# Sixteen looked-up fields instead of fourteen, inner pairs moved inside the last step, rows turned earlier

## The diff under test

Two fields join the groups of three, so that four groups of four fields are looked up; four gathers for each of two fields leave each of the four blocks (416 to 384). Which row quarter of the bank a field's lookup uses is now its place in the group, and ScalarE copies it by `look_pieces`. The inner pairs of the last step stand fifth in it. Rows are turned by a table of leads, 0 to 5 projections ahead, in place of 2 (first block) or 3. The ring of products has 5 slots in place of 6. At the start the zeroing of `W1` on ScalarE moves to the fifth projection, since one table is staged there, and the last table split is reordered around the first products.

```diff
-    return twin + across[1:] + across[:1]
+    return across[1:5] + twin + across[5:] + across[:1]
...
-GROUPS = [[36, 37, 38, 39], [0, 2, 3], [24, 9, 22, 23], [28, 30, 27]]
+GROUPS = [[36, 37, 38, 39], [0, 24, 2, 3], [16, 9, 34, 23], [28, 22, 30, 27]]
...
+def look_pieces(q):
+
+    found = []
+    for s, f in enumerate(GROUPS[q]):
+        J, r = f // CF, f % CF
+        if found and found[-1][0] == J and found[-1][2] == r and found[-1][1] != 1 and found[-1][3] != 1:
+            found[-1] = (J, found[-1][1], r + 1, found[-1][3])
+        else:
+            found.append((J, r, r + 1, s))
+    return found
...
+LEADS = [[0, 2, 3, 4, 4, 4, 3, 3, 2, 3], [0, 5, 5, 5, 4, 4, 3, 3, 3, 4]]
...
-            TURN_AT[max(-2, CYCLE_OF[(_o, FIRST_UNIT[_c])] - (3 if _o else 2))].append((_o, _c))
+            TURN_AT[max(-2, CYCLE_OF[(_o, FIRST_UNIT[_c])] - LEADS[_o > 0][_c])].append((_o, _c))
...
-X_SLOTS, R_SLOTS, P_SLOTS, Z_SLOTS = 12, 7, 6, 10
+X_SLOTS, R_SLOTS, P_SLOTS, Z_SLOTS = 12, 7, 5, 10
...
@@ scalar
+            split_hi(2)
             for g in range(-2, G + 1):
-                for q, at in SPLIT_AT.items():
-                    if g == at - 1:
-                        split_hi(q)
-                    if g == at + 1:
-                        split_mid(q)
+                if g == 4:
+                    act.wait_ge(low_split, 2 * SPLIT[3] + 2)
+                    nc.scalar.activation(W1[:].rearrange("p t n -> p (t n)").rearrange("p (b n) -> p b n", n=P),
+                                         ident[:].unsqueeze(1).to_broadcast([P, ZT * H1 // P, P]), ACT.Copy, scale=0.0
+                                         ).then_inc(W1_zeroed, 1)
+                if g == -1:
+                    split_mid(2)
...
@@ vector
-            for g in range(-2, G):
-                for q, at in SPLIT_AT.items():
-                    if g == at + 1:
-                        split_low(q)
-                if g >= 0:
+            for n in HOT_AT[-2]:
+                one_hot(*LOOK_OF_PART[n])
+            split_rest(2)
+
+            for m, n in enumerate(HOT_AT[-1]):
+                if m == ONES:
+                    multiply(0, 0)
+                    multiply(0, 1)
+                one_hot(*LOOK_OF_PART[n])
+            split_low(2)
+            for g in range(G):
+                if g:
                     multiply(g, 0)
                     multiply(g, 1)
                 for n in HOT_AT[g]:
                     one_hot(*LOOK_OF_PART[n])
-                for q, at in SPLIT_AT.items():
-                    if g == at:
-                        split_rest(q)
...
@@ tensor, look
-                        f = field % CF
-                        last = nc.tensor.matmul(misc[f * DIM:(f + 1) * DIM, 0:N],
+                        last = nc.tensor.matmul(misc[s * DIM:(s + 1) * DIM, 0:N],
```

More of the change, by code:

```diff
@@ L157 @@
 KC, KP = 10, 125
-GROUPS = [[36, 37, 38, 39], [0, 2, 3], [24, 9, 22, 23], [28, 30, 27]]
+GROUPS = [[36, 37, 38, 39], [0, 24, 2, 3], [16, 9, 34, 23], [28, 22, 30, 27]]
 LOOKED = [f for fs in GROUPS for f in fs]
-VOCAB = {36: 1250, 37: 1250, 38: 1000, 39: 1000, 0: 1000, 2: 1250, 3: 1250, 24: 1000, 9: 1250, 22: 1250, 23: 1250,
-         28: 1250, 30: 1000, 27: 1250}
+VOCAB = {36: 1250, 37: 1250, 38: 1000, 39: 1000, 0: 1000, 24: 1000, 2: 1250, 3: 1250, 16: 1250, 9: 1250, 34: 1000,
+         23: 1250, 28: 1250, 22: 1250, 30: 1000, 27: 1250}
 FIRST_LOOK = [0, 0, 0, 0]
 SPLIT_ORDER = [0, 1, 3, 2]
-SPLIT_AT = {2: -1}
 def looks_of(o, J):
@@ L393, in dlrm_tower @@
         spare_z = z[:, ZT:, :].rearrange("p s n -> p (s n)")
[L394 to L400, removed]
+        spare_h1, spare_W1 = (t[:].rearrange("p m n -> p (m n)") for t in (h1, W1))
+        T = CF * KC * DIM
+        stage = [prods[:, 0:T], prods[:, 2 * T:3 * T], spare_h1[:, 0:T], spare_W1[:, 0:T]]
+        rest = [prods[:, T:2 * T], prods[:, 3 * T:4 * T], spare_z[:, 0:T], spare_W1[:, T:2 * T]]
         stage, rest = ([t.rearrange("p (f n) -> p f n", n=KC * DIM) for t in ts] for ts in (stage, rest))
@@ L416, in dlrm_tower @@
         W_zeroed, stage_zeroed, W1_zeroed = sem("W_zeroed"), sem("stage_zeroed"), sem("W1_zeroed")
+        dense_zeroed = sem("dense_zeroed")
         select_zeroed, constants, rows_zeroed = sem("select_zeroed"), sem("constants"), sem("rows_zeroed")
@@ L525, in _ @@
             load_W(5)
-            sp.wait_ge(W1_zeroed, 1)
+            sp.wait_ge(dense_zeroed, 1)
             load_dense(0)
@@ L533, in _ @@
                 load_W(c)
+            sp.wait_ge(W1_zeroed, 1)
             for t, row, at, m in W1_LOADS[:len(W1_LOADS) // 2]:
@@ L538, in _ @@
                 sp.dma_start(W1[row:row + m, t, :], W_top1[at:at + m, :]).then_inc(mlp_loaded, 16)
-            sp.wait_ge(rest_made, 2 * SPLIT[3] + 2)
             sp.dma_start(W2[:], W_top2.rearrange("(m p) n -> p m n", p=P)).then_inc(mlp_loaded, 16)
@@ L564, in _ @@
             for n, (o, c) in enumerate(TURNS):
-                if n < 2:
-                    pool.wait_ge(rows_zeroed, n + 1)
+                if n in (0, 1, 5):
+                    pool.wait_ge(rows_zeroed, min(n, 2) + 1)
                 if n >= R_SLOTS:
@@ L626, in keep_look @@
                 act.wait_ge(ones_used, LOOK_PART[(o, q, KC - 1)] + 1)
-                for J, lo, hi in pieces(GROUPS[q]):
+                for J, lo, hi, s in look_pieces(q):
                     if free_of(o, J):
                         act.wait_ge(multiplied, free_of(o, J))
-                    last = nc.scalar.activation(x_of(o, J)[lo * DIM:hi * DIM, :], misc[lo * DIM:hi * DIM, 0:ROWS[o]],
-                                                ACT.Copy)
+                    last = nc.scalar.activation(x_of(o, J)[lo * DIM:hi * DIM, :],
+                                                misc[s * DIM:(s + hi - lo) * DIM, 0:ROWS[o]], ACT.Copy)
                 last.then_inc(misc_kept, 1)
@@ L678, in _ @@
             nc.scalar.activation(dense[:].rearrange("p t r d -> p t (r d)"),
[L679 to L682, removed]
+                                 ident[:].unsqueeze(1).to_broadcast([P, SUBS, P]), ACT.Copy, scale=0.0
+                                 ).then_inc(dense_zeroed, 1)
             split_hi(0)
@@ L727, in _ @@
             nc.vector.memset(stage[0][3 * DIM:, 2:4, :], 0.0)
-            nc.vector.memset(stage[3][3 * DIM:, 1:2, :], 0.0)
-            nc.vector.memset(stage[2][3 * DIM:, 0:1, :], 0.0)
-            nc.vector.memset(stage[1][3 * DIM:, 0:1, :], 0.0).then_inc(stage_zeroed, 1)
+            nc.vector.memset(stage[3][3 * DIM:, 2:3, :], 0.0)
+            nc.vector.memset(stage[2][3 * DIM:, 2:3, :], 0.0)
+            nc.vector.memset(stage[1][3 * DIM:, 0:2, :], 0.0).then_inc(stage_zeroed, 1)
             dve.wait_ge(ident_made, 2)
@@ L735, in _ @@
             nc.vector.memset(rows[:, 1:5], 0.0).then_inc(rows_zeroed, 1)
-            beside = [(LOOKED.index(f), f, n) for f, n in ((36, 4), (0, 1), (2, 2), (24, 1), (9, 1), (22, 2), (28, 1),
-                                                           (30, 1), (27, 1))]
+            beside = [(LOOKED.index(f), f, n) for f, n in ((36, 4), (0, 1), (24, 1), (2, 2), (16, 1), (9, 1), (34, 1),
+                                                           (23, 1), (28, 1), (22, 1), (30, 1), (27, 1))]
             def to_half(t0, t1, runs):
@@ L833, in _ @@
             nc.vector.memset(select[:], 0.0).then_inc(select_zeroed, 1)
+            nc.vector.memset(rows[:, 5:7], 0.0).then_inc(rows_zeroed, 1)
             for k in range(KC):
```

## What the kernel has to compute

```python
e = jnp.stack([tbl_f[ids[:, f]] for f in range(40)], axis=1)        # 2048 x 40 x 32
xi, xj = e[:, iidx, :], e[:, jidx, :]                               # 780 pairs i < j
z = jnp.einsum('bpd,pde,bpe->bp', xi, bilinear_matrices, xj)
h = jnp.concatenate([z, dense_ctx], axis=1)
h = jnp.maximum(h @ W_top1 + b_top1, 0.0)                           # 796 x 512
h = jnp.maximum(h @ W_top2 + b_top2, 0.0)                           # 512 x 256
y = h @ W_top3                                                      # 256 x 1
```

## Baseline

| | before |
|---|---|
| median of 3 runs | 807.45 us |
| profiled execution, its own time | 811.34 us |
| its span | 809.5 us |
| TensorE (PE) busy | 738.9 us, 91% |
| VectorE (DVE) busy | 585.4 us, 72% |
| ScalarE (ACT) busy | 190.6 us, 24% |
| GpSimd (POOL) busy | 410.8 us, 51% |
| mean granted TensorE clock | 0.966 |
| gathers (L576) | 416, mean 985 ns |
| one-hots (L776) | 160, 109.5 us in all |

### One profiled run, no edit

One profiled execution on the slowest core, in us unless ns is written; L12 is line 12 of the kernel. 1 busy time (PEld: TensorE's weight loads), 2 busy tenths in 40 slices (PEclk: granted clock), 3 DMA queues, 4 the chain that ended last, 5 costly groups with the idle time before them and its releaser, 6 DMA issues. The chain is left out here.

```text
span 809.5 us, 15492 instructions
## 1 busy us (share of the span) xinstructions
PE 738.9 (91%) x6512; PEld 229.9 (28%) x6512; DVE 585.4 (72%) x624; ACT 190.6 (24%) x301; POOL 410.8 (51%) x423
## 2 busy tenths in 40 slices
PE   3758898999699979999899999999899999998998
PEld 2222223322133222323233232323233222222232
DVE  6756778879495776868696797879686678866810
ACT  6331211221204301321305211321305302132002
POOL 5444555455564656656665465555655555650000
PEclk9978999999699998999999999999999999999999
DMA  4452341220002010110001201110001000000000
GB/s 102 96 90 48 65 72 38 61 53 11 11 10 56 12 29 11 22 27 11 11 11 21 46 14 27 24 23 11 11 11 13 11 12 11 11 12 1 2 1 1
DMA packets 62457, 22.45 MB, mean 28 GB/s; under 512 B 46281, under 2 KB 61574, under 8 KB 62388
## 3 DMA queue, kind: packets, MB, share of 16 engines
q1 hardware_dynamic: 49047, 14.57, 8.1%
q0 software_dynamic: 13312, 6.84, 6.9%
q10 hardware_dynamic: 28, 0.06, 0.0%
HBM read 21.36 MB, written 0.07 MB: 26 GB/s over the span
## 5 line engine op out<-in xcount | busy, mean ns | idle before, releaser
L576 POOL DMA_INDIRECT rows<-in_tbl,idx x416 | 410.0, 985 | 316.3 <-DMA rows<-in_tbl,idx 209.4
L812 DVE TENSOR_TENSOR prod<-U,x_T 128x1024 f32<-128x1024 f32 x280 | 328.7, 1216 | 83.0 <-PE U L920 60.4
L920 PE MATMUL U<-x_T,W 32*128 32x512 f32 x1184 | 202.2, 653 | 29.7 <-DVE prod L812 17.3
L945 PE MATMUL bank_z<-prod,select 128*32 128x512 f32 x1600 | 221.0, 622 | 0.7 <-ACT z L610 0.7
L776 DVE TENSOR_SCALAR ones<-idx_wide,row_of 125x2048 bf16<-125x2048 f16 (+1 forms) x160 | 109.5, 705 | 28.9 <-PE misc L871 19.2
L871 PE MATMUL misc<-ones,tabs 125*32 125x512 bf16 x1680 | 126.9, 392 | 3.2 <-issue 1.7
L812 DVE TENSOR_TENSOR prod<-U,x_look 128x1024 f32<-128x1024 f32 x80 | 94.3, 1218 | 39.6 <-PE U L920 31.6
L920 PEld LDWEIGHTS U<-x_T,W 32*128 32x128 f32 x1184 | 60.5, 185 | 133.7 <-issue 78.7
L972 PE MATMUL misc<-z,W 128*32 128x512 f32 x728 | 91.1, 592 | 0.0
L871 PEld LDWEIGHTS misc<-ones,tabs 125*32 125x32 bf16 x1680 | 56.2, 100 | 94.3 <-issue 59.6
L945 PEld LDWEIGHTS bank_z<-prod,select 128*32 128x32 f32 x1600 | 32.3, 109 | 159.7 <-issue 126.9
(11 more groups left out here) (63 smaller groups left out, 273.5 us busy)
## 6 DMA issues: line engine op xcount, KB each, us to landing
rows<-in_tbl,idx POOLq DMA_INDIRECT x416
idx_wide<-idx_rows SPq DMA_DIRECT2D x7, 500.0 KB
idx_wide<-idx_rows SPq DMA_DIRECT2D x8, 375.0 KB
W<-in_W_top SPq DMA_DIRECT2D x100, 8.0 KB
W<-_L_rec_bilinear_matrices SPq DMA_DIRECT2D x72, 16.0 KB, 2.8
prod<-in_tbl SPq DMA_DIRECT2D x4, 156.2 KB
W<-in_W_top SPq DMA_DIRECT2D x35, 2.0 KB
W<-_L_rec_bilinear_matrices SPq DMA_DIRECT2D x4, 128.0 KB
```

Source lines behind the costliest of these rows:

```text
L576: nc.gpsimd.indirect_dma_start(out=rows[:, n % R_SLOTS, t, f, :], out_offset=None, in_=tables[field][:, :], in_offset=bass.IndirectOffsetO ...
L812: last = nc.vector.tensor_tensor(to[:, :, m * N:(m + n) * N].rearrange("p r (m n) -> p r m n", m=n), U[:, at:at + 2, m * N:(m + n) * N].re ...
L920: last = nc.tensor.matmul(U[:, at + r % 2, m * N:(m + 1) * N], W[row, at_W:at_W + P], x_of(o, a)[row, :], start=True, stop=True, skip_grou ...
L945: last = nc.tensor.matmul(bank_z[r * DIM:(r + 1) * DIM, 0:N], sel, prod[:, (2 * g + r // 2) % P_SLOTS, r % 2, m * N:(m + 1) * N], start=(k ...
```

## A guess before measuring

TensorE, busy 91% of the span, was taken to bound the kernel. From 807.5 us, 30 of waits and 8 of clock came off and 7 of costs went on, about 776.5; allowing for new waits it said 779, range 766 to 796.

## Timing with the edit

The kernel now needs 2.5% less time.

The changed kernel takes 794.11 us, the median of 10 runs (779.73 to 806.92), against 804.87 us for the kernel before, the median of 10 runs measured with it (800.05 to 810.15). The ratio is 0.9745, with a 95% interval of 0.9672 to 0.9817: 1.8 to 3.3% faster. The ratio leaves out runs over 1.5% above the fastest of their kernel and so rests on 779.73 and 789.10 for the changed one; the medians of all runs differ by only 1.3%, so the size of the gain is less sure than the interval.

A forecast was written before the change was run, and what follows sets the result against it.

The forecast's parts named there:

- rows are turned earlier: ScalarE's copies after a turn: turning rows earlier takes most of 6.7 us of TensorE waits, counted as 5 us.
- its 30 us: TensorE waits removed: 13.8 us inner pairs, 5 earlier turns, 4 gathered rows, 7 first products at the start.
- The inner pairs fifth: Last step of each block: placed fifth, the pairs give ScalarE four projections more and 13.8 us of waits vanish.
- Gathered rows: 7.9 us of TensorE waits: 8 fewer gathers per block against turns wanting rows earlier; half counted, 4 us.
- The start: First products ahead of the last table split save 7 us of a 9.9 us wait; tables and wider broadcasts cost 3.
- The clock: TensorE's clock, lower after stalls: about 6 us back from 200 to 222 us and some at the start, 8 us.
- The looks cost TensorE nearly nothing: TensorE's lookups: two parts take 1.48 us with three fields (18 matmuls) or four (24), so nothing more.
- The way to the other side: Not faster: rows wanted two projections earlier arrive no sooner, blocks stall longer on gathers, clock falls, 808 us; within 1% 0.07, slower 0.03.

The follow-up runs named there:

- all eight combinations of the change's parts: Kernel before with or without each of sixteen fields (with new start, five product slots), inner pairs fifth, new leads; ratios to kernel before 0.9745 to 1.0148.

## Review

### Why the prediction was right on the direction, and what it had wrong

The prediction was 779 us, 766 to 796, faster with chance 0.9. The time of 794.11 us lies in the range, at its end; as ratios, 779 of 807.45 is 0.965 and the measured one is 0.9745 (0.9672 to 0.9817), or 0.987 by the medians of all runs. The direction and the engine were right: TensorE's idle time fell by 19.6 us (70.6 to 51.0) and the span by 18.6, with TensorE as busy as before. The causes were weighed wrongly. That the sum came near is in part luck: one term was counted far too low and others far too high.

**The main cause is that rows are turned earlier.** With the table of leads alone put into the kernel before, it took 796.33 us against 814.09, a ratio of 0.9774, which can't be told from the 0.9745 of the whole change; that is 11 to 26 us. The table says how many projections ahead rows are turned: 2 in the first block and 3 in the others before, mostly 3 to 5 after. With that table alone taken out of the changed kernel, it took 822.46 us against 814.09, slower than before. The prediction gave this part 5 of its 30 us. With a lead of 2, as in the first block, the turn is the last thing that TensorE does before the projection that needs the rows, so ScalarE's copy has no work to hide behind; each further projection of lead puts some in between. The timeline of the changed kernel without the leads, for ScalarE and then TensorE (start us, length us, instructions, idle before):

```profile
166.07 1.19 ACT L630 ACTIVATE x_T<-U 32x512 f32<-32x512 f32 x2 [8.74 <-remote]
167.29 0.63 ACT L667 ACTIVATE x_twin<-x_T 64x512 f32<-64x512 f32 x1
```

```profile
163.33 0.66 PE L908 MATMUL U<-ident,rows 128*128 128x128 f32 x4
167.31 2.05 PE L934 MATMUL U<-x_T,W 32*128 32x512 f32 x8 [3.32 <-ACT x_T L630]
```

Turn, copy, projection, with TensorE idle for 3.32 us. With all of the change, the same kind of copy runs beside a projection that doesn't need it; both engines in one timeline:

```profile
100.36 0.66 PE L909 MATMUL U<-ident,rows 128*128 128x128 f32 x4
...
100.95 1.24 PE L935 MATMUL U<-x_T,W 32*128 32x512 f32 x8
101.28 1.19 ACT L631 ACTIVATE x_T<-U 32x512 f32<-32x512 f32 x2 [6.00 <-PE U L909]
```

Without the leads such waits sum to 29.0 us in the profile, with them to 8.3. Of the 29.0, 25.6 stand in the first block, where the lead was 2. TensorE's idle time differs by 16.5 us (67.5 and 51.0), since other waits grew, and the two spans by 24.8 (815.7 and 790.9). Over the profiles of all eight combinations of the change's parts, waits of projections on copies of turned rows and of the twin sum to 17.6 to 29.4 us with the leads as before, and to 4.4 to 9.0 with the new ones.

**The inner pairs fifth: 13.8 us were counted, and the step that failed was adding them to what the leads bring.** The wait did vanish, but with the pairs moved alone the kernel took 802.06 us against 809.56, a ratio of 0.9928 (0.9892 to 0.9964): 3 to 9 us. Where the longest twin wait stood, from the fourth to the fifth copy of a finished bank, that kernel is as short as the whole change (20.08 us, 21.15 and, before, 31.25). The leads alone cut the twin wait to 2.5 us as well, since the copies then start a projection earlier. Moving the pairs on top of the leads changes nothing that these runs can measure (0.9774 and 0.9835; with sixteen fields 0.9820 and 0.9745, all intervals overlapping). So two remedies for one wait were counted as two gains. Why the pairs alone gained less than the wait that vanished stays open; 6.3 us of new waits on copies of looked-up rows are part of it in their profile.

**Gathered rows: 4 us were counted, 7.9 vanished, and the sixteen fields earned no time.** The fields alone, with five product slots and the new start, gave 818.91 us, a ratio of 1.0148, with no wait for gathered rows left in the profile but 19.6 us on copies of turned rows. In the stretch where the longest wait for gathered rows had stood (the eighth to the ninth bank copy) they did gain: 27.26 us in place of 34.68. The two added fields leave parts of two chunks to gather, so that their turned rows take two copies (1.19 us) in place of one (0.60), and ScalarE is busy 13.5 us longer in all (190.6 to 204.1); with a short lead that is waited for. That the copies are the reason for the loss is argued from these rows and not shown: no run varied them alone, none had the fields without the five slots and the new start, and the kernel with the pairs moved alone has 17.6 us of such waits with fourteen fields. In the third block all four kernels with sixteen fields and five slots took longer, 182.4 to 184.8 us against 178.9 to 180.2 for the four without. With the new leads the times show no cost (0.9774 and 0.9820; with the pairs moved 0.9835 and 0.9745).

**The start: 7 us less 3 were counted, and no gain can be made out.** The 9.9 us wait on the first products went, as forecast. But the looks around it have wider masks and later index broadcasts: TensorE's second projection, which had started at 58.09 us, started at 56.50, and the first finished bank was copied at 103.26 us in place of 103.69. One pair of profiles doesn't price it: over the profiles of all eight combinations of the change's parts the second projection starts at 52.42 to 57.12 us with the new start and at 58.09 to 60.40 with the old, but the first finished bank is copied at 98.18 to 109.86 us with the new and at 99.95 to 103.97 with the old. VectorE (start, length, instruction, idle before) shows the masks that wait for broadcasts, before:

```profile
36.59 2.88 DVE L776 TENSOR_SCALAR ones<-idx_wide,row_of 125x1536 bf16<-125x1536 f16 x5 [2.40 <-DMA idx_wide<-idx_rows]
```

and after:

```profile
27.44 4.06 DVE L787 TENSOR_SCALAR ones<-idx_wide,row_of 125x2048 bf16<-125x2048 f16 x6 [1.27 <-DMA idx_wide<-idx_rows]
...
38.47 3.40 DVE L787 TENSOR_SCALAR ones<-idx_wide,row_of 125x2048 bf16<-125x2048 f16 x5 [1.06 <-DMA idx_wide<-idx_rows]
```

The third look's masks start 1.9 us later (38.47 against 36.59). Five of them take 3.40 us in place of 2.88. And its copy by ScalarE starts at 54.01 us, in place of 47.62. The masks alone don't explain that: TensorE came to the third look later as well, since its first projection started at 42.43 us in place of 38.16, after a wait of 3.42 us on a copy of turned rows.

**The clock: 8 us were counted; they came in some stretches and not in the sum.** The fourth to the fifth bank copy went from 31.25 to 21.15 us and its granted clock from 0.78 to 1.00, with 8.9 us of waits taken out (3.57 for rows, 5.33 for the twin). The eighth to the ninth fell by 7.8 us for one wait of 4.37. The other kernels bear this out: the three with a wait for gathered rows there (4.37 us before, 3.6 with the pairs alone, 4.8 with pairs and leads) took 34.55 to 34.77 us at a granted clock of 0.90, the five without one 26.27 to 28.68 us at 1.00. Three of these, with pairs and leads, with the fields alone and with the leads alone (stretch, length, busy us of PE, PEld, DVE, ACT and POOL, granted clock, DMA share, GB/s):

```profile
272.18:306.73 34.55, 29.75 (x292) 9.56 (x284) 24.80 (x26) 2.49 (x5) 20.53 (x21) 0.90 0.13 22
281.05:308.31 27.26, 26.72 (x272) 8.59 (x276) 23.88 (x24) 4.13 (x7) 16.38 (x16) 1.00 0.16 29
279.92:308.60 28.68, 28.26 (x280) 9.59 (x276) 22.84 (x25) 2.48 (x4) 16.62 (x18) 1.00 0.14 25
```

So there a stall cost more than its length. But over the whole span the mean clock rose only from 0.966 to 0.981 and TensorE's busy time did not fall (738.9 to 739.9 us, with 2.2 us more for the looks): other waits brought low clock elsewhere, as from 560 to 580 us (0.91), behind a wait of 2.60 us on a copy of looked-up rows. The Trainium skill, "TensorE: Matmul & The Clock Gate", Part 1, says that the clock is gated to half, 1.2 of 2.4 GHz, when the array idles; the trace agrees in part, with a projection of eight matmul records at 1.14 us and, behind some of the waits, at 2.05 to 2.09; behind the wait of 3.27 us before 604.63 it still took 1.14.

**The looks cost TensorE nearly nothing, as forecast**: 126.9 us for 1680 matmuls, 129.1 us for 1920.

**The way to the other side did not happen.** Rows wanted earlier did come late in one kernel: with pairs and leads, but not the fields, TensorE waited 23.6 us for them. It still took 796.55 us, a ratio of 0.9835.

### What to carry to other kernels

When several waits follow one producer (turn, copy, then twin or projection), don't add up the edits that shorten them: here a later consumer and an earlier producer each took most of the twin wait away, and both together measured no better than the earlier producer alone, which shortened the other waits too. Count how much of the waiting engine's own work lies between the producer's issue and the consumer; where it is none, one more step of lead is the cheapest thing to try. Before a shift between two profiles is taken for an effect, look how far apart two profiles lie where the kernels issue the same instructions. Added work on an engine that is a quarter busy may still cost time when it lengthens a copy that someone waits for; that is argued here, not shown.

### What the runs showed of the hardware that was not expected

The changed kernel varies more from run to run than the one before (779.73 to 806.92 us against 800.05 to 810.15), and its shortest spans have the highest granted clock: 777.9 us at 0.996, 787.3 at 0.987 and, the longest, 805.1 at 0.975. The clock is not all of it, since two spans at 0.981 are 790.9 and 802.0 us. Which stalls make the difference isn't shown, since the profile is of one execution.

Waits for gathered rows did not follow how early rows are wanted. They came to 7.9 us before, to 0.3 with the leads alone and to 23.6 with the pairs fifth as well, though the last two turn their rows at the same projections; their ratios are 0.9774 and 0.9835. One such wait before, 4.37 us at 302.93 us, met a group of gathers that took GpSimd 4.11 us to see landed, where the two ahead of it took 1.69 and 1.63:

```profile
286.79 0.94 POOL L576 DMA_INDIRECT rows<-in_tbl,idx  x1 [1.69 <-DMA rows<-in_tbl,idx]
...
293.40 1.36 POOL L576 DMA_INDIRECT rows<-in_tbl,idx  x1 [1.63 <-DMA rows<-in_tbl,idx]
...
303.05 0.94 POOL L576 DMA_INDIRECT rows<-in_tbl,idx  x1 [4.11 <-DMA rows<-in_tbl,idx]
```

Why that landing was slow stays open.
